# An audio tower's group loop: 34 wrapping slots in place of 43, and another order of TensorE's work in a slot

**Profile.** The page is one execution under the profiler, slowest core; times in us unless marked ns, Lnnn a source line. Parts: engine busy times, 40 slices in busy tenths (PEclk is TensorE's granted clock), DMA queues, the critical chain, the costliest instruction groups (busy, mean ns, idle before and its releaser), DMA issues. The chain is left out here.

```text
span 3465.5 us, 55683 instructions
## 1 busy us (share of the span) xinstructions
PE 2876.9 (83%) x15156; PEld 2417.7 (70%) x15156; DVE 2354.1 (68%) x7723; ACT 1876.6 (54%) x3526; POOL 1221.7 (35%) x1042
## 2 busy tenths in 40 slices
PE   7998788888888888888888888888888854998885
PEld 5886577777777777777777777777777743777664
DVE  3221677777777777777777777777777734776774
ACT  2110556565655565556556555665565533766664
POOL 0000232233332232323322223232222332888887
PEclk9998899999999999999999999999999967999998
DMA  5331310000000000000000000000000006998986
GB/s 164 112 125 61 134 44 15 14 16 15 16 17 22 15 15 14 16 16 16 16 22 15 14 14 17 15 16 19 19 15 14 14 15 201 220 216 207 210 206 120
DMA packets 138668, 212.53 MB, mean 61 GB/s; under 512 B 42720, under 2 KB 106720, under 8 KB 128352
## 3 DMA queue, kind: packets, MB, share of 16 engines
q1 hardware_dynamic: 71984, 175.26, 15.7%
q0 software_dynamic: 64896, 35.24, 7.7%
q10 hardware_dynamic: 1584, 0.15, 0.0%
HBM read 145.23 MB, written 64.87 MB: 61 GB/s over the span
## 5 line engine op out<-in xcount | busy, mean ns | idle before, releaser
L1093 POOL TENSOR_TENSOR g_lo<-g_raw,g_hi 128x444 fp32r<-128x444 f32 x256 | 288.7, 1128 | 991.9 <-ACT g_hi L874 991.9
L790 PE MATMUL bank<-ident,a 111*111 111x111 f32 (+3 forms) x2048 | 322.4, 280 | 323.1 <-ACT a L851 318.2
L851 ACT ACTIVATE a<-bank,ntau 111x221 f32<-111x221 f32 (+1 forms) x1024 | 399.5, 443 | 339.7 <-DVE ntau L1013 336.8
L790 PEld LDWEIGHTS bank<-ident,a 111*111 111x111 f32 (+3 forms) x2048 | 230.7, 157 | 455.8 <-ACT a L851 397.7
L1530 POOL DMA_INDIRECT out_T<-yrow,ids x280 | 452.1, 1615 | 152.2 <-issue 82.7
L804 PE MATMUL bank<-at_full,v_full 111*128 111x222 f32 (+1 forms) x2048 | 496.4, 366 | 0.0
L753 PE MATMUL bank<-k_full,q_only 128*111 128x222 f32 (+1 forms) x2048 | 488.3, 362 | 1.9 <-ACT a L851 1.9
L997 DVE MAX8 cand<-bank 111x8 f32<-111x221 f32 (+1 forms) x1024 | 353.1, 386 | 188.3 <-PE bank L753 179.9
L753 PEld LDWEIGHTS bank<-k_full,q_only 128*111 128x111 f32 (+1 forms) x2048 | 361.1, 181 | 65.0 <-issue 17.3
L878 ACT ACTIVATE at_full<-bank 111x442 f32<-111x442 f32 x512 | 272.5, 532 | 222.7 <-PE bank L790 221.9
L1000 DVE MATCH_REPLACE8 z_rest<-cand,bank 111x221 f32<-111x221 f32 (+1 forms) x1024 | 379.7, 379 | 0.0
(11 more groups left out here) (213 smaller groups left out, 6056.9 us busy)
## 6 DMA issues: line engine op xcount, KB each, us to landing
wb<-wblk SPq DMA_DIRECT2D x70, 1024.0 KB
raw<-in_xT SPq DMA_DIRECT2D x32, 792.0 KB, 5.7
xr<-bins SPq DMA_DIRECT2D x70, 288.0 KB, 3.5
wblk<-wpack SPq DMA_DIRECT2D x9, 1024.0 KB, 4.8
h_scratch<-stage SPq DMA_DIRECT2D x8, 888.0 KB, 5.0
h_next<-h_scratch SPq DMA_DIRECT2D x32, 222.0 KB, 6.4
h_res<-h_scratch SPq DMA_DIRECT2D x32, 222.0 KB, 5.2
out_T<-brow SPq DMA_DIRECT2D x32, 222.0 KB
```

The lines of the kernel that those rows point to most:

```text
L790: last = nc.tensor.transpose(at[0:NI[jc], jc * TP + c * IC:jc * TP + c * IC + NI[c]], a[u % 2][0:NI[c], c, jc * IC:jc * IC + NI[jc]], iden ...
L851: last = nc.scalar.activation(a[u % 2][0:NI[c], c, 0:T], z[u % 2][0:NI[c], c * TP:c * TP + T], ACT.Relu, bias=ntau[0:NI[c], u, c:c + 1])
L1093: nc.gpsimd.tensor_tensor(g_lo[d % 2][:], g_raw[d % 2][:], g_hi[d % 2][:].bitcast(F32), ALU.subtract).then_inc(g_lo_done, 1)
```

**Old kernel.**

- time, median of 3 runs (us): 3465.8 (3459.92 to 3471.63)
- profiled execution's own time / its span (us): 3467.36 / 3465.5
- busy, share of the span: PE 83%, PEld 70%, DVE 68%, ACT 54%, POOL 35%
- granted TensorE clock, mean: 0.946
- one pass of the loop (us): 76.6

**Reference program.**

```python
h = _L0_tok_ref(x, ...)                                   # patch embedding, three patch sizes
h = h + _L0_attn_ref(_layernorm(h, axis=-1), W_qkv, W_out, b_out)
h = h + _L0_ffn_ref(_layernorm(h, axis=-1), gate_w, gate_b, sw1, sb1, sw2, sb2, rw1, rb1, rw2, rb2)

def sparsemax(z):                                         # in _L0_attn_ref, over the keys
    z_sorted = jnp.flip(jnp.sort(z, axis=-1), axis=-1)
    cssv = jnp.cumsum(z_sorted, axis=-1)
    support = 1.0 + r * z_sorted > cssv
    k = jnp.sum(support, axis=-1, keepdims=True)
    tau = (jnp.take_along_axis(cssv, k - 1, axis=-1) - 1.0) / k.astype(z.dtype)
    return jnp.maximum(z - tau, 0.0)
...
hs = gelu(t @ sw1 + sb1); shared = hs @ sw2 + sb2.sum(0)  # in _L0_ffn_ref; routed: top 2 of 8 experts
```

**Patch.** The group takes 34 slots. Unit u has its scores in slot 2u, relu in 2u+1, transposes in 2u+4 and its product with the values in 2u+5; the last unit's transposes and values wrap to slots 0 and 1 of the next body, where they belong to `f`, as do the output sum and the whole second layer norm (which now uses the shared banks and not a score bank). On PE a slot's order becomes scores, transposes, values, up, down, shared products; it was up, scores, down, transposes, values, shared products. On ACT the relu comes ahead of the GELU of the slot. Up products stand every 2 to 3 slots in place of every 4. The four `v` products of the second half of the heads move from slots 34 to 42 of the body before to slots 2 to 8. The arithmetic is the same.

```diff
-SLOTS = 43
+SLOTS = 34
...
-UP_EVERY, DN_AFTER = 4, 3
+DN_AFTER = 3
...
 def scores_at(s):
-    return unit_at(s, -1) if s > 3 else {0: 1, 2: 2}.get(s)
-SCORES0_AT, ATTENTION0_AT = 38, 40
+    return unit_at(s, 0)
...
 def transposes_at(s):
-    return unit_at(s, 2)
+    return unit_at(s, 4) if s else UNITS - 1
 def values_at(s):
-    return unit_at(s, 4) if s > 5 else 0 if s == 5 else None
-OUT_AT, OVER_AT = 35, 32
+    return unit_at(s, 5) if s != 1 else UNITS - 1
+OUT_AT, OVER_AT = 2, 31
...
-SHARED = {1: [("logits", 0, "f")], 3: [("xrow", 0, "f")], 9: [("prefix", 0, "f")], 33: [("base", 0, "f")],
-          5: [("q", 2, "h")], 6: [("k", 2, "h")], 14: [("q", 3, "h")], 16: [("k", 3, "h")],
-          10: [("mean", 0, "n")], 12: [("var", 0, "n")], 18: [("spread", 0, "n")],
-          20: [("v", (0, 0, 0), "n")], 22: [("q", 0, "n")], 24: [("v", (0, 1, 0), "n")],
-          25: [("k", 0, "n")], 26: [("v", (1, 0, 0), "n")], 28: [("v", (1, 1, 0), "n")],
-          30: [("q", 1, "n")], 32: [("k", 1, "n")],
-          34: [("v", (0, 0, 1), "n")], 36: [("mean2", 0, "h")], 37: [("v", (0, 1, 1), "n")],
-          40: [("v", (1, 0, 1), "n")], 42: [("v", (1, 1, 1), "n")]}
-COMBINE_AT = 32
+SHARED = {2: [("v", (0, 0, 1), "h")], 3: [("mean2", 0, "f")], 4: [("v", (0, 1, 1), "h")], 5: [("var2", 0, "f")],
+          6: [("v", (1, 0, 1), "h")], 7: [("spread2", 0, "f")], 8: [("v", (1, 1, 1), "h")], 9: [("logits", 0, "f")],
+          10: [("q", 2, "h")], 11: [("xrow", 0, "f")], 12: [("k", 2, "h")], 13: [("mean", 0, "n")],
+          15: [("prefix", 0, "f"), ("q", 3, "h")], 16: [("k", 3, "h")], 17: [("var", 0, "n")], 19: [("spread", 0, "n")],
+          21: [("v", (0, 0, 0), "n")], 22: [("v", (0, 1, 0), "n")], 24: [("q", 0, "n")],
+          25: [("v", (1, 0, 0), "n")], 26: [("k", 0, "n")], 28: [("v", (1, 1, 0), "n")],
+          31: [("q", 1, "n")], 32: [("k", 1, "n")], 33: [("base", 0, "f")]}
+UP_AT = {9: 0, 11: 1, 14: 2, 16: 3, 19: 4, 21: 5, 24: 6, 26: 7}
+COMBINE_AT = 31
...
             def pe_body(pe, body):
                 for s in range(SLOTS):
-                    d = up_at(s)
-                    if body.f and d is not None:
...
                     if body.h and scores_at(s) is not None:
                         pe_scores(pe, body, scores_at(s), this_group(body))
-                    if body.n and s == SCORES0_AT:
-                        pe_scores(pe, body, 0, next_group(body))
...
+                    if unit_part(body, transposes_at(s)):
+                        pe_transposes(pe, body, transposes_at(s))
+                    if unit_part(body, values_at(s)):
+                        pe_values(pe, body, values_at(s))
+                    if body.f and up_at(s) is not None:
+                        pe_up(pe, body, up_at(s))
+                    if body.f and dn_at(s) is not None:
+                        pe_dn(pe, body, dn_at(s))
                     for k, _, what, arg in uses(body, s):
                         pe_shared(pe, body, k, what, arg)
...
             def act_body(act, body):
                 for s in range(SLOTS):
+                    if body.h and attention_at(s) is not None:
+                        act_attention(act, attention_at(s), this_group(body))
                     d = up_at(s)
...
             def dve_body(dve, body, newton):
-                for s in range(SLOTS + 1):
+                for s in range(SLOTS):
+                    if body.f and s == OUT_AT:
+                        dve.wait_ge(res_loaded, body.at(1, f=1) * 16)
+                        dve.wait_ge(y_done, body.at(1, f=1))
+                        nc.vector.scalar_tensor_tensor(out=h2[:], in0=y[:, 0:NT], scalar=bo[:], in1=h_res[:],
+                                                       op0=ALU.add, op1=ALU.add).then_inc(h2_done, 1)
...
-                    if body.h and s in LN2:
-                        dve.wait_ge(ln2_pe, body.at({"var": 1, "spread": 2}[LN2[s]], h=2))
```

More of the change, by code:

```diff
@@ L107 @@
 SLACK = 6
-SHARED = {1: [("logits", 0, "f")], 3: [("xrow", 0, "f")], 9: [("prefix", 0, "f")], 33: [("base", 0, "f")],
[7 rows of a table removed]
-EXP_AT, SOFTMAX_AT, TOP2_AT, IDS_AT = 4, 4, 5, 6
-COMBINE_AT = 32
+SHARED = {2: [("v", (0, 0, 1), "h")], 3: [("mean2", 0, "f")], 4: [("v", (0, 1, 1), "h")], 5: [("var2", 0, "f")],
[6 rows of a table added]
+UP_AT = {9: 0, 11: 1, 14: 2, 16: 3, 19: 4, 21: 5, 24: 6, 26: 7}
+EXP_AT, SOFTMAX_AT, TOP2_AT, IDS_AT = 10, 11, 13, 12
+COMBINE_AT = 31
 def scatter_at(s):
-    return (s - 12) // 3 if s % 3 == 0 and 12 <= s < 36 else None
-SQUARE1_AT, SQUARE2_AT = 11, 37
-LN2 = {38: "var", 40: "spread"}
+    return (s - 17) // 2 if s % 2 and 17 <= s < 33 else None
+SQUARE1_AT, SQUARE2_AT = 14, 4
 N_SHARED = {k: sum(x[2] == k for v in SHARED.values() for x in v) for k in "fhn"}
@@ L533, in build @@
             x2_done = sem("x2_done")
-            ln2_pe = sem("ln2_pe")
             z_done = sem("z_done")
@@ L616, in this_group @@
                 return lambda count, each: body.at(count, h=each)
-            def next_group(body):
-                return lambda count, each: body.at(count, n=each)
             def loads_weights(body):
@@ L630, in up_at, with unit_count, unit_part @@
             def up_at(s):
-                return s // UP_EVERY if s % UP_EVERY == 0 and s // UP_EVERY < SBLOCKS else None
+                return UP_AT.get(s)
             def dn_at(s):
-                return up_at(s - DN_AFTER) if s >= DN_AFTER else None
+                return UP_AT.get(s - DN_AFTER)
+            def unit_count(body, u, more):
+                return body.at(u + more - (UNITS if u == UNITS - 1 else 0), h=UNITS)
+            def unit_part(body, u):
+                return u is not None and (body.f if u == UNITS - 1 else body.h)
             def either(eng, flag_reg, general):
@@ L647, in sp_body @@
                 if body.h:
-                    wait(sp, h2_done, body.at(0, h=1))
+                    wait(sp, h2_done, body.at(body.f, f=1))
                     sp.dma_start(h_res[:], hs[body.g]).then_inc(res_loaded, 16)
@@ L725, in pe_shared @@
                     last = three(sh[0:IC, :], x1_hi[:, rows], x1_lo[:, rows], wvo_hi[:, cols], wvo_lo[:, cols])
-                elif what == "mean2":
-                    pe.wait_ge(h2_done, body.at(1, h=1))
-                    last = ln_product(pe, sh, "mean", h2)
                 else:
@@ L733, in pe_shared @@
                         pe.wait_ge(ln1_sq, body.at(1, n=1))
-                    else:
-                        pe.wait_ge(ln1_rs, body.at(1, n=1))
-                    last = ln_product(pe, sh, what, h_next)
+                    elif what == "spread":
+                        pe.wait_ge(ln1_rs, body.at(1, n=1))
+                    elif what == "mean2":
+                        pe.wait_ge(h2_done, body.at(1, f=1))
+                    elif what == "var2":
+                        pe.wait_ge(ln2_sq, body.at(1, f=1))
+                    else:
+                        pe.wait_ge(ln2_rs, body.at(1, f=1))
+                    last = ln_product(pe, sh, what.rstrip("2"), h2 if what == "mean2" else h_next)
                 last.then_inc(sh_done, 1)
@@ L755, in pe_scores, with pe_up @@
                 last.then_inc(z_done, 1)
+            def pe_up(pe, body, d):
+                e, fb = divmod(d, FB)
+                cols = slice(e * WCH + fb * P, e * WCH + (fb + 1) * P)
+                if d == 0:
+                    pe.wait_ge(x2_done, body.at(1, f=1))
+                    if body.i is None and body.nf == 0:
+                        pe.wait_ge(w_lo_done, NSH)
+                wait(pe, gelu_done, body.at(d, f=SBLOCKS))
+                three(up[:, 0:NT], ew_hi[:, cols], ew_lo[:, cols], x2_hi[:], x2_lo[:]).then_inc(up_done, 1)
@@ new lines, in pe_dn @@
+            def pe_dn(pe, body, d):
+                e, fb = divmod(d, FB)
+                cols = slice(e * WCH + 512 + fb * P, e * WCH + 512 + (fb + 1) * P)
+                if d == 0:
+                    wait(pe, comb_done, body.at(0, f=1))
+                pe.wait_ge(g_lo_done, body.at(d + 1, f=SBLOCKS))
+                last = three(dn[:, 0:NT], ew_hi[:, cols], ew_lo[:, cols], g_hi[d % 2][:], g_lo[d % 2][:],
+                             start=d == 0, stop=d == SBLOCKS - 1)
+                if d == SBLOCKS - 1:
+                    last.then_inc(dn_done, 1)
@@ new lines, in pe_transposes @@
+            def pe_transposes(pe, body, u):
+                wait(pe, at_full_done, unit_count(body, u, 0))
+                pe.wait_ge(relu_done, unit_count(body, u, 1))
+                for jc in range(2):
+                    for c in range(2):
+                        last = nc.tensor.transpose(
+                            at[0:NI[jc], jc * TP + c * IC:jc * TP + c * IC + NI[c]],
+                            a[u % 2][0:NI[c], c, jc * IC:jc * IC + NI[jc]], ident[0:NI[c], 0:NI[c]])
+                last.then_inc(at_done, 1)
@@ new lines, in pe_values @@
+            def pe_values(pe, body, u):
+                p, b, j = head_of(u)
```

(66 more changed lines are left out.)

**Predicted.** The prediction took a PE-DVE-ACT ring to bound the loop: 76.6 us a pass less 11.6 of DVE waits plus 2.3 given back, about 67.3; 9.3 saved over about 30 passes is 280 us, giving 3185 us, from 3110 to 3290.

**Outcome.** Slower: a run takes 3.7% more time than it did.

The changed kernel took 3589.34 us (median of 4 runs, 3588.18 to 3601.28) beside 3463.28 us for the kernel before (3459.92 to 3471.63): a ratio of 1.0368, interval 1.0339 to 1.0398. It is slower by 126 us; 3185 us had been forecast.

What follows compares the result with a forecast made beforehand.

Steps and rivals of the forecast that it cites:

- a ring of PE, DVE and ACT: In the loop: PE writes scores, DVE finds the threshold, ACT applies it, PE transposes before issuing the next scores; 76.6 us a pass.
- PE's time at a lowered clock: Part of PE's busy 65.0 us a pass in the loop ran at a lowered clock behind gaps and should shrink.
- DVE's waits for the output sum, in the second layer norm and for scores: Loop waits of DVE that the new order and the wrap were to remove: 57.8 us in five passes, 11.6 a pass.
- a way to slower: Values first in a slot wait for ACT's copy: 20.3 us a pass against 11.6 removed, about 3727 us; slower given 0.07.
- Scores first: On PE, scores ahead of an earlier unit's transposes, so a threshold no longer waits behind them; part of 11.6 us a pass.
- two loads that do not mesh: DVE and PE, equal loads coupled by only two score banks, would not mesh exactly: 2.3 us a pass given back.

**Why the prediction was wrong.**

The main cause of the measured outcome: the changed kernel is 126 us slower because PE stands still at most products with the values (12.7 of the 16 a pass), which now come ahead of the slot's other products, until ACT has copied that unit's transposes, and ACT's in-order list has that copy behind the next unit's relu and, above all, behind GELU pairs, table loads and evictions. 14.3 us a pass were lost there, against 9.1 us at the transposes that went away, and DVE's wait for the next scores, which stand behind those values, grew from 5.4 to 13.0 us. It was shown from both ends. With the copy alone moved ahead of all these on ACT (the early copy), the kernel took 3320.8 us, and the wait at the values fell to 2.4 us a pass; moved ahead of the GELU pairs and evictions but left behind the relu, 3352.94 us; with the copy where the change has it and the product with the values moved to the end of its slot on PE, 3348.21 us. The kernel before took 3463 to 3474 us beside them. With the values moved only behind the shared experts' up and down products it took 3461.99 us: that one point of order is as large as the whole loss.

- *What bounds the loop.* The prediction saw a ring of PE, DVE and ACT rather than one full engine. That was right: over 2000 us of the loop PE was busy for 64.7 us a pass before and 66.1 after, and its busy time and its waits fill the loop (of 383 us, 313.85 busy and 69.8 of waits after the change, 340.30 and 42.2 with the early copy). It also expected PE's time at a lowered clock to shrink with the gaps; the gaps grew, and the granted clock was 0.95 after, 0.96 before.
- *What the change takes away.* It was to remove DVE's waits for the output sum, in the second layer norm and for scores, 11.6 us a pass together. Those for the output sum went (17.1 us in five passes before, no such row after), and so did most of those in the second layer norm (13.7 us in five passes, then 2.1 in 4.74) and PE's 9.1 us a pass at the transposes. Yet DVE's waits at two steps of the first layer norm grew from 1.0 us in five passes to 14.0 in 4.74, and the wait for scores did not go but more than doubled.
- *The step that failed.* The prediction named a way to slower, values that wait for ACT's copy, priced it at 0.73 us of transposes and a 0.54 us copy for each of 16 units, 20.3 us a pass, and then left it out of the sum, since other products mostly stand between. The price was not too low: 12.7 waits a pass of 1.1 us each, 14.3 us, were measured. What failed is the overlap: the products between were taken to cover the copy, which took the copy to start as soon as PE has written the transposes. ACT works through its list in order. In one of the longest gaps of the trace the transposes were written at 1660.3 us, but a GELU pair, a table load and an exponential ran first and the copy began at 1662.76. Nor did the products between help much: the q product that stood between transposes and values in that gap ended at 1660.91 us and covered 0.6 us, and an up product also puts its own GELU pair (0.63 + 0.57 us) on ACT ahead of the copy. In the kernel before GELU pairs stood ahead of the copy as well, but the values came two slots behind the transposes, behind the transposes of another unit, and they never waited for the copy (0.0 us idle over the whole span, against 465.4 after). So the trace of before held no such wait to read; it had to be read from the tables, by writing down PE's and ACT's lists for three units.
- *Scores first.* Standing first in their slot gained nothing while everything of the slot before them stood behind the late copy. With the copy moved, DVE's wait for scores was 5.8 us a pass (5.4 before), so they seem to have brought little there either; no run took scores back to their old place. What that kernel gains against the one before, 4.1 us a pass, is on PE: its waits fell from 55.4 / 5 = 11.1 to 42.2 / 5.28 = 8.0 us a pass, those at the transposes being gone, and its busy time from 326.23 / 5 = 65.2 to 64.4 us.
- *The size of what was left.* Even with that wait nearly gone the pass took 72.5 us and not 67.3: PE was busy for 64.4 us (65.0 was assumed) and waited 8.0 us, where 2.3 us had been allowed for two loads that do not mesh. So 3185 us would have been missed on that term as well: 5.2 us in 30 passes is 156 us, about the 136 us between 3185 and 3320.8.

The Trainium skill (PSUM — Partial Sum Buffer, section "Engine vs sequencer instructions") states that ScalarE's queue is strict first-in, first-out, and that matmuls start and complete in program order. The trace agrees: the copy at 1662.76 us waited for its turn behind work that it did not depend on, and the slot's products behind the values waited with them.

What stays open: the early copy and the values at the end of their slot, both at once, gave 3482.35 us; the two gains of 268 and 241 us did not add but shrank to 107. The rows point at GELU and other work that ACT then does behind its wait for the transposes (6.5 us a pass of PE's waits, 1.4 with the early copy alone), and at PE's longer busy time at a lower granted clock; neither was tried by itself. Nor did a run give the values back their second slot behind the transposes.

**What to carry to other kernels.**

When a stage is moved by some slots, write out each engine's list for three consecutive units and ask of every wait what stands ahead of the awaited instruction on the engine that does it; its own inputs may be the smaller part. A wait put early in a slot holds back everything behind it in that slot, so what needs no wait belongs ahead of it, or the awaited instruction further ahead on its engine: here either edit alone took over 240 us off. Two edits that each break such a ring need not add: here both together took off 107 us.

**What the runs showed of the hardware.**

Some gaps of PE cost more than their length. Behind the 2.42 us gap at 1660.9 to 1663.3 us the granted clock fell, as the stretches of the timeline after the change show (start and end; span; PE, PEld, DVE, ACT, POOL busy with counts; granted clock; DMA share and GB/s):

```profile
1661.00:1663.30 2.30, 0.00 (x0) 0.00 (x0) 2.05 (x10) 2.27 (x5) 1.12 (x1) 1.00 0.00 0
1663.30:1665.00 1.70, 1.67 (x5) 1.54 (x6) 0.73 (x3) 1.66 (x4) 0.00 (x0) 0.56 0.00 0
1665.00:1667.00 2.00, 2.00 (x9) 1.86 (x8) 0.00 (x0) 1.97 (x3) 0.00 (x0) 0.52 0.00 0
1667.00:1669.00 2.00, 2.00 (x14) 1.90 (x13) 1.04 (x4) 1.60 (x3) 1.32 (x2) 1.00 0.00 0
```

From 1663.3 to 1667 us PE ran mostly at the lower of its two levels (1.2 GHz; the granted clock of the two stretches is 0.56 and 0.52): the first matmul of the up product took 0.88 us (0.45 for one of the same shape in the q product at 1660.06, at a clock of 1.00), and the four of the values took 1.72 (1.02 at 1640.63, at 1.00), just where the scores that DVE waits for stood behind them.

It was not so behind each gap. Two gaps at the values in neighbouring passes both lasted 2.00 us and ended at 1616.31 and 1696.43 us; behind the first the clock stayed up, behind the second it fell, to 0.63 in the next 3.6 us:

```profile
1616.30:1618.30 2.00, 1.99 (x13) 1.93 (x13) 0.82 (x4) 1.23 (x3) 1.61 (x2) 1.00 0.00 0
1696.40:1698.40 2.00, 1.97 (x8) 1.81 (x9) 0.73 (x3) 1.25 (x3) 1.64 (x2) 0.81 0.00 0
```

Over the loop's 2000 us from 600 on, the granted clock was 0.96 before, 0.95 after the change and 0.99 with the early copy. With the early copy and the values last in their slot it was 0.92, though PE was busy for 86% of that stretch (1716.20 us), more than after the change (1636.71).
